# Two token streams through the cross-attention and expert stages that follow the local layers, with the expert gate applied behind the down products

## What was changed

The end of the local layers and the stages L2X, L2F and L3X are put on one list of steps per engine (END), in which a step is a stream (0 or 1) with a stage (x for L2X, g for the norm and gate of the mixture, h for spreading the gate, m and w for the mixture, y for L3X); 22, 23 and 24 with a capital letter are the old steps of the last units. Each stage is cut to 256 tokens, so the mixture issues 64 up and 64 down products of 256 columns. ScalarE copies the eight spread gate rows into ARENA; down products sum the four chunks of one expert in one of two banks, and VectorE multiplies that sum by the gate and adds it to X, once per expert. The up products use two PSUM banks in place of four, and a down product follows its up product by 4 steps in place of 18. The last layer's mixture uses the same functions. Expert weights are loaded in halves, at other points. In the first stage (L0X), the transposes and value products are grouped by four, and eight filler matmuls are added.

```diff
+            for t in range(NT + 1):
+                if t < NT:
+                    for m in range(4):
+                        l0x_turn(pe, t, m)
+                if t == 0:
                     l0x_score(pe, 3, 1)
-                if i >= 2:
-                    l0x_pv(pe, (i - 2) // 4, (i - 2) % 4)
-                if i == 11:
+                else:
+                    for m in range(4):
+                        l0x_pv(pe, t - 1, m)
+                if t == NT - 1:
                     l0x_out(pe, 0)
             l1x_keys_tensor(pe)
+            keep_warm(pe, 3, bank=5)
             l0x_out(pe, 1)
+            keep_warm(pe, 5, bank=5)
 
...
+        END = {
+            "pe": "0x0 23T1 0x1 23C0 0x2 23T2 0x3 23T3 0x4 23C1 0x5 0x6 0x7 0g0 24F0 0g1 0g2 24F1 0g3 24F2 0m0 0m1 24F3 0m2 24F4 "
+                  "0m3 0m4 0m5 0g4 0m6 24F5 24F6 0m7 0h0 0h1 24F7 0h2 0m8 0m9 0h3 1x0 0m10 1x1 0h4 0m11 1x2 0m12 0m13 1x3 0m14 1x4 "
+                  "0m15 0m16 1x5 0m17 1x6 0m18 0m19 0m20 1x7 0m21 0m22 0m23 1g0 0m24 1g1 0m25 0m26 0m27 0m28 1g2 0m29 1g3 0m30 0m31 "
+                  "0m32 0m33 0m34 0m35 1m0 1m1 1m2 1m3 1g4 1m4 1m5 1m6 1m7 1h0 1h1 1m8 1m9 1h2 1m10 1h3 1h4 1m11 1m12 1m13 0y0 1m14 "
+                  "1m15 1m16 1m17 1m18 1m19 1m20 1m21 1m22 1m23 1m24 1m25 1m26 0y1 1m27 1m28 0y2 1m29 0y4 1m30 1m31 1m32 1m33 0y5 "
+                  "1m34 0y6 1m35 1y0 1y1 1y2 1y4 1y5 1y6",
+            "act": "23X3 0x0 23T1 23T2 23T3 22D1 0x1 0x2 23D0 0x3 23D1 0g0 24F1 0g1 0m0 24F3 0m1 0m2 0m3 0m4 24F4 0m5 0m6 24F5 24F6 "
+                   "0h0 0h1 0m7 0h2 0m8 0m9 1x0 0h3 0m10 0m11 0m12 0m13 0m14 1x1 0m15 1x2 0m16 0m17 1x3 0m18 0m19 0m20 0m21 0m22 "
+                   "0m23 1g0 0m24 0m25 0m26 0m27 0m28 0m29 1g1 0m30 0m31 1m0 1m1 1m2 1m3 1m4 1m5 1m6 1m7 1h0 1m8 1m9 1h1 1h2 1m10 "
+                   "1h3 1m11 1m12 1m13 1m14 1m15 1m16 1m17 1m18 1m19 1m20 1m21 1m22 1m23 0y0 1m24 1m25 1m26 1m27 1m28 1m29 0y1 1m30 "
+                   "0y2 1m31 1y0 1y1 1y2",
+            "dve": "23P0 23P1 23P2 23P3 22F0 22F2 22S1 22F3 22S2 22E0 22F4 22E1 22F5 0v0 22F6 22S3 22E2 22E3 23S0 22F7 23S1 0z0 23E0 "
+                   "23S2 23E1 23S3 23E2 23E3 0x0 0x1 0x2 0x3 0x4 0x5 0g0 24F0 0g1 0g2 24F2 24F3 0g3 24F4 0g4 24F5 24F6 24F7 1z0 1x0 "
+                   "0h0 0w0 1x1 0w1 1x2 1x3 0w2 1x4 1x5 0w3 0w4 1g0 1g1 0w5 1g2 1g3 0w6 1g4 0w7 1h0 1w0 1w1 1w2 1w3 1w4 0y0 1w5 0y1 "
+                   "0y3 0y4 1w6 0y5 1w7 1y0 1y1 1y3 1y4 1y5",
+            "pool": "0x0 0v0 0g0 0s0 24F2 1x0 0s1 0s2 0s3 1g0 0s4 0y0 0s5 0s6 1y0 0s7",
+        }
...
+        def steps(engine):
+            for i in range(-2, UNITS // 2 - 1):
                 for step in ORDER[engine].split():
-                    u, what, n = 2 * i + int(step[0]), step[1], int(step[2:] or 0)
-                    if what == "F":
...
+        def through_units(engine, attend, project, feed, tail):
+            for u, what, n in steps(engine):
+                if what.islower():
+                    tail(u, what, n)
+                elif what == "F":
+                    if 0 <= u // 2 - 1 < UNITS // 2:
+                        feed(u // 2 - 1, n)
+                elif 0 <= u < UNITS:
+                    (project if what in "PNRK" else attend)(u, what, n)
...
-            through_units("dve", attend, lambda u, what, n: l1f_project_vector(dve, u, what, n), lambda i, n: l1f_ff_vector(dve, i, n))
-            dve.wait_ge(p_y, 2 * DEPTH * NS + 1)
-            for b in range(NS):
-                for rows, y in channels(b):
-                    ins = dve.tensor_tensor(X[rows, b * TS:(b + 1) * TS], X[rows, b * TS:(b + 1) * TS], y, ALU.add)
...
+        def cross_tensor(pe, k, b, n):
+            j, ln, o = 2 * k + b, (LN_L2X, LN_L3X)[k][b], b * TS
+            A, B = CROSS_BANKS[k, b]
+            if n == 0:
+                pe.wait_ge(x_done, (X_L1F, X_L2F)[k][b])
...
+            elif what == "h" and n < NE // 2:
+                if n < 2:
+                    pe.wait_ge(m_gt, 6 * k + 6)
+                else:
+                    pe.wait_ge(m_all, 4 * k + n - 1)
+                for i in range(2):
+                    mm = pe.matmul(PS[:, (A, B)[n % 2], i * TS:(i + 1) * TS], G_SEL[:, 2 * n + i:2 * n + i + 1].to_broadcast([P, P]), d["GB"],
+                                   start=True, stop=True)
+                mm.then_inc(m_bc, 1)
+            elif what == "h":
+
+                pe.wait_ge(m_all, 4 * k + 3)
+                pe.matmul(PS[:, A, 0:TS], M_B2[:, s, :], d["GT"][0:NE, :], start=True, stop=True).then_inc(m_bc, 1)
+            else:
+                if n < NM:
+                    e, c, g = n // NC, n % NC, k * NM + n
+                    if n == 0 and k == 0:
+                        pe.wait_ge(p_max, 8 * UNITS)
+                    if n % (NM // 2) == 0:
+                        pe.wait_ge(moe_w[2 * n // NM], 32 * (s + 1))
+                    if n == 0 and not s:
+                        pe.wait_ge(ln_out, LN_L2F[k] + 1)
+                    if g >= 2:
+                        pe.wait_ge(m_act, g - 1)
+                    pe.matmul(PS[:, Z_BANKS[g % 2], 0:TS], M_W1[:, e, c, :], src, start=True, stop=True).then_inc(m_z, 1)
+                i = n - LAG
+                if i >= 0:
+                    e, c, g = i // NC, i % NC, k * NM + i
+                    if g == 0:
+                        pe.wait_ge(p_pte, 4 * UNITS)
+                    if c == 0 and e >= 2:
+                        pe.wait_ge(m_acc, 16 * k + 2 * (e - 2) + 2)
+                    elif c == 0 and k:
+                        pe.wait_ge(m_acc, 16 * (k - 1) + 2 * (e + NE - 2) + 2)
+                    pe.wait_ge(m_act, g + 1)
+                    pe.matmul(PS[:, ACC_BANKS[e % 2], 0:TS], M_W2[:, e, c, :], M_H[g % NH_RING], start=c == 0, stop=c == NC - 1).then_inc(m_down, 1)
+
...
+                act.activation(G_ALL[k % 2][:, 2 * n:2 * n + 2, :], PS[:, (A, B)[n % 2], :].rearrange("p (e n) -> p e n", e=2),
+                               ACT.Copy).then_inc(m_all, 1)
+            else:
+                e, c, g = n // NC, n % NC, k * NM + n
+                act.wait_ge(m_z, g + 1)
+                if g >= NH_RING:
+                    act.wait_ge(m_down, g - NH_RING + 1)
+                act.activation(M_H[g % NH_RING], PS[:, Z_BANKS[g % 2], 0:TS], ACT.Relu if s else ACT.Gelu,
+                               bias=M_B1[:, s, e, c:c + 1]).then_inc(m_act, 1)
...
+            elif what == "h":
+
+                dve.wait_ge(m_bc, 5 * k + 5)
+                dve.tensor_tensor(dst, base, PS[:, A, 0:TS], ALU.add).then_inc(m_acc, 1)
+            else:
+                dve.wait_ge(m_down, k * NM + (n + 1) * NC)
+                dve.wait_ge(m_all, 4 * k + n // 2 + 1)
+                dve.tensor_tensor(M_T[n % 2], G_ALL[k % 2][:, n, :], PS[:, ACC_BANKS[n % 2], 0:TS], ALU.mult).then_inc(m_acc, 1)
+                dve.wait_ge(m_acc, 16 * k + 2 * n + 2)
+                ins = dve.tensor_tensor(dst, dst, M_T[n % 2], ALU.add)
+                ins.then_inc(m_acc if n < NE - 1 else h_r if s else x_done, 1)
+
...
@@ -1627,7 +1748,13 @@
             pe.wait_ge(h_r, 1)
             ln2_tensor(pe, LN_N1, H_XR, TQ)
             pe.wait_ge(h_n1, 1)
-            moe_tensor(pe, 1, 1, G3, H_N1, TQ)
+            moe_tensor(pe, 2, "g", 3)
+            for j in range(NM + LAG):
+                moe_tensor(pe, 2, "m", j)
+                if j == 5:
+                    moe_tensor(pe, 2, "g", 4)
+                if 7 <= j < 12:
+                    moe_tensor(pe, 2, "h", j - 7)
             pe.wait_ge(h_r, 2)
...
             for dst, name in ((CONVW, "L3F_conv"), (WQKV3, "L3F_wqkv"), (WO3, "L3F_wo"), (B3, "L3F_b"), (BV3, "L3F_bv")):
                 sp.dma_start(dst, a[name]).then_inc(l3_loaded, 16)
-            sp.wait_ge(x_done, 6)
-            sp.dma_start(M_W1, a["L3F_w1"]).then_inc(moe_w, 16)
-            sp.dma_start(M_W2, a["L3F_w2"]).then_inc(moe_w, 16)
-
-            sp.wait_ge(x_done, 8)
+
+            def load_experts(layer, part):
+                r = slice(part * NE // 2, (part + 1) * NE // 2)
+                sp.dma_start(M_W1[:, r, :, :], a[layer + "_w1"][:, r, :, :]).then_inc(moe_w[part], 16)
+                sp.dma_start(M_W2[:, r, :, :], a[layer + "_w2"][:, r, :, :]).then_inc(moe_w[part], 16)
+
+
+            sp.wait_ge(p_pv, 2 * (UNITS - 2))
+            load_experts("L2F", 0)
+            sp.wait_ge(p_pv, 2 * UNITS)
+            load_experts("L2F", 1)
+            sp.wait_ge(m_down, NM + NM // 2)
+            load_experts("L3F", 0)
+            sp.wait_ge(m_down, 2 * NM)
+            load_experts("L3F", 1)
+
```

More of the change, by code:

```diff
@@ L200, in build @@
         LN_L0X, LN_L0F, LN_L1X, LN_L1F, LN_BLOCKS = 0, 2, 4, 6, 8
-        LN_L2X, LN_L2F, LN_L3X, LN_L3F, LN_N1, LN_N2 = range(LN_BLOCKS + DEPTH * NS, LN_BLOCKS + DEPTH * NS + 12, 2)
+        LN_L2X, LN_L2F, LN_L3X = [[LN_BLOCKS + DEPTH * NS + k for k in ks] for ks in ((-1, 2), (0, 3), (4, 5))]
+        LN_L3F, LN_N1, LN_N2 = range(LN_BLOCKS + DEPTH * NS + 6, LN_BLOCKS + DEPTH * NS + 12, 2)
```

(211 more changed lines are left out.)

440 lines of the change are left out of this document (156 added, 284 removed).

## What the kernel has to compute

```python
x = x + L1_ffn(LN(x))                  # six local-attention layers, shown only by name
x = x + L2_xattn(LN(x), ctx)           # q = LN(x) Wq + bq, 77 keys and values from ctx, Wo
x = x + L2_moe(LN(x))
x = x + L3_xattn(LN(x), ctx, mask)     # scores = x ctx^T * sqrt(128) + mask * -1e9; no projections
x = x + L3_ffn(LN(x))                  # conv, self-attention, LN, dense mixture, LN
def L2_moe(x):
    p = softmax(x @ Wg + bg)                            # [512, 8]
    v, i = top_k(p, 2); v = v / sum(v)
    w = onehot(i, 8) weighted by v                      # [512, 8]
    h = gelu(einsum('sd,edf->sef', x, W1) + b1)         # e = 8, f = 512
    y = einsum('sef,efd->sed', h, W2) + b2
    return einsum('sed,se->sd', y, w)
```

## Where the time went without the edit

| what | before |
|---|---|
| time, median of 3 runs | 900.78 us (898.74 to 902.63) |
| profiled execution: its time, and its span | 901.31 us, 899.5 us |
| TensorE busy over the span | 800.6 us (89%) |
| VectorE, ScalarE, GpSimd busy | 592.1, 507.8, 387.2 us |
| granted TensorE clock, 650 to 655 us | 0.50 |
| granted TensorE clock, 665 to 680 us | 0.61 |
| granted TensorE clock, 680 to 700 us | 0.76 |
| granted TensorE clock, 700 to 720 us | 0.69 |
| granted TensorE clock, 720 to 860 us | 1.00 |
| TensorE busy, 640 to 665 us | 16.63 of 25 us |
| TensorE busy, 665 to 680 us | 10.44 of 15 us |

### Profiler output for the unedited kernel

One profiled execution on the slowest core, in us unless ns is written; L12 is line 12 of the kernel. 1 busy time (PEld: TensorE's weight loads), 2 busy tenths in 40 slices (PEclk: granted clock), 3 DMA queues, 4 the chain that ended last, 5 costly groups with the idle time before them and its releaser, 6 DMA issues.

```text
span 899.5 us, 18319 instructions; the slowest of 8 cores (888.4 to 899.5 us)
## 1 busy us (share of the span) xinstructions
PE 800.6 (89%) x7165; PEld 515.1 (57%) x7174; DVE 592.1 (66%) x1176; ACT 507.8 (56%) x911; POOL 387.2 (43%) x480
## 2 busy tenths in 40 slices
PE   7689987799989899999899898999768999988998
PEld 5364373356556555656565665556647644653487
DVE  1738765588878878787888788787512244347544
ACT  1426413477777777777777777777521352126552
POOL 3225414665757566665657575666306000000000
PEclk9879999799999999999999999999876699999999
DMA  7400000121113112210311221111106000500000
GB/s 214 140 1 1 0 2 0 36 71 54 25 49 83 54 48 55 77 55 25 107 55 25 57 75 54 49 49 37 42 1 207 1 0 1 186 2 2 1 0 7
DMA packets 20976, 43.78 MB, mean 49 GB/s; under 512 B 7613, under 2 KB 10780, under 8 KB 19996
## 3 DMA queue, kind: packets, MB, share of 16 engines
q1 hardware_dynamic: 20892, 42.62, 16.4%
HBM read 31.47 MB, written 0.13 MB: 35 GB/s over the span
## 4 chain that ended last, share of the span: by engine, by line
PE 51%; DVE 23%; issue 9%; ACT 7%; POOL 6%; DMA 2%; SPq 1%; DVEq 0%; POOLq 0%; ACTq 0%
PE PS L972 7%; DVE ARENA L1147 6%; PE PS L161 5%; PE PS L1431 5%; PE PS L1426 5%; PE PS L952 5%; POOL ARENA L1224 2%; PE PS L1008 2%; DVE ARENA L1150 2%; PE PS L935 2%; PE PS L1009 2%; POOL ARENA L1217 2%; DMA BANDS<-c_bands 2%; PE PS L981 2%; PE PS L129 2%
## 5 line engine op out<-in xcount | busy, mean ns | idle before, releaser
L1217 POOL TENSOR_TENSOR ARENA<-ARENA 128x256 f32<-128x256 f32 x192 | 135.5, 730 | 87.6 <-DVE ARENA L1147 87.5
L972 PE MATMUL PS<-WQKV,Y 128*128 128x512 f32 x288 | 152.2, 630 | 11.1 <-DVE ARENA L1147 6.4
L145 POOL TENSOR_TENSOR LN_R<-LN_S,NHALF 128x2 f32<-128x2 f32 (+1 forms) x32 | 22.1, 698 | 283.1 <-DVE LN_S L140 283.0
L1147 DVE TENSOR_TENSOR ARENA<-PS,ARENA 128x1024 f32<-128x1024 f32 x96 | 117.1, 1220 | 9.6 <-ACT ARENA L1065 9.2
L1205 POOL TENSOR_TENSOR ARENA<-ARENA 128x384 f32<-128x384 f32 x96 | 78.5, 829 | 58.3 <-DVE ARENA L1110 58.3
L1224 POOL TENSOR_TENSOR ARENA<-ARENA 128x512 f32<-128x512 f32 x96 | 98.6, 1053 | 1.9 <-ACT ARENA L1058 0.6
L1065 ACT ACTIVATE ARENA<-PS 128x512 f32<-128x512 f32 x96 | 57.3, 597 | 61.4 <-PE PS L972 61.4
L972 PEld LDWEIGHTS PS<-WQKV,Y 128*128 128x128 f32 x288 | 47.2, 191 | 50.6 <-issue 22.5
L981 PE MATMUL PS<-IDF,ARENA 128*128 128x128 f32 x384 | 59.3, 288 | 12.2 <-ACT ARENA L1079 8.1
L1028 ACT ACTIVATE ARENA<-PS 128x512 f32<-128x512 f32 x96 | 57.6, 600 | 22.2 <-PE PS L935 22.2
L1108 DVE TENSOR_REDUCE ARENA<-ARENA 128x4 f32<-128x384 f32 x96 | 52.1, 543 | 20.8 <-ACT ARENA L1023 20.6
(11 more groups left out here) (337 smaller groups left out, 1538.1 us busy)
## 6 DMA issues: line engine op xcount, KB each, us to landing
WQKV<-L1F_qkv SPq DMA_DIRECT2D x12, 768.0 KB, 5.1
MOEW<-MOEW SPq DMA_DIRECT2D x36, 256.0 KB, 3.4
MOEW<-L2F_w SPq DMA_DIRECT2D x2, 2048.0 KB, 12.3
MOEW<-L3F_w SPq DMA_DIRECT2D x2, 2048.0 KB, 13.2
WO<-L1F_wo SPq DMA_DIRECT2D x6, 512.0 KB
W<-L1F_w SPq DMA_DIRECT2D x6, 341.0 KB
MOEW<-MOEW SPq DMA_DIRECT2D x12, 128.0 KB, 3.2
MOEW<-L0F_g SPq DMA_DIRECT2D x1, 1024.0 KB, 7.5
```

Of the source, the lines that this page charges most:

```text
L972: pe.matmul(PS[:, proj_bank(p), :], tokens(i % NS)[:, t * P:(t + 1) * P], W_QKV[:, g, q, :], start=True, stop=True).then_inc(p_proj, 1)
L1147: dve.tensor_tensor(L_T12[p % 2].rearrange("p k (h d) -> p k h d", h=8), raw, both, ALU.mult).then_inc(p_t12, 1)
L1217: ins = pool.tensor_tensor(qk[:, :, v, :], t1[:, :, v, :], t2[:, :, 1 - v, :], ALU.add)
```

## Expected

TensorE's products bound the mixture, 55 us at full clock; only waiting around them could go. L3X would end at 751 instead of 785.7 us, 35 less, net 34 after small costs: 867 us, range 854 to 882.

## Measured

The edit saved 2.9% of the run time.

| | before | after |
|---|---|---|
| time, median | 901.70 us (4 runs) | 876.15 us, ratio 0.9708 (0.9662 to 0.9754) |
| profiled execution: its time, its span | 901.31, 899.5 us | 875.80, 874.0 us |
| a second measurement | 901.83 us (7 runs) | 873.39 us, ratio 0.9672 (0.9654 to 0.9690) |

The account below looks back on a forecast made before the run.

Parts of the forecast that it names:

- The mixture's products cost the same when cut to 256 columns: Mixture L2F: 64 products of 512 columns need 55 us at full clock; cutting them to 256 columns leaves that sum alone.
- The last output projection slips: Local tail: stream 0's 12 us L2X chain puts the last WO projection near 662, stream 1's X near 683, not 676.5.
- From there, 68 us to the end of L3X: Stream 1's X near 683, its mixture from near 709 to 741, L3X's end at 751 us against 785.7 before.
- the 28 steps that were left of stream 0's mixture: Stream 0's mixture: about 8 of 36 steps done by stream 1's X; the other 28 need about 21 us.
- Stream 1's L3X stays exposed with 10 us: End of the merged stretch: stream 1's L3X is not overlapped, 10 us where 13 were measured for 512 tokens.
- The last layer gains nothing and ends with one more operation: Last layer's mixture: no gain from the change, and one more VectorE operation at its end.
- The regrouped first stage costs 1 to 2 us: First stage L0X: regrouping its work may cost 1 to 2 us.
- The way to the other side: Merged stretch: streams wait for each other, clock 0.7, products 79 us, tail 10 later, near 908 us; slower: chance 0.03.

## Afterwards

### Why the prediction was right on the whole, and where its terms were off

The prediction said 867 us, range 854 to 882, 34 us less; measured are 876.15 and, in a second measurement, 873.39 us, 25.6 and 28.4 us less. The main cause is the one it named, overlap. Before, the cross-attentions and the mixture between the local layers and the last one stood in series behind the local layers, with TensorE's clock at 0.61 to 0.76 from 665 to 720 us; the change runs stream 0 inside the local tail and stream 1 inside stream 0's mixture. In three kernels with 256-token halves that differ in the order of their steps alone (all of them with VectorE's wait for late constants moved behind the attention), no overlap at all takes 921.3 us, overlap of the two streams alone 898.8 us, and overlap with the local tail too 867.7 us. Against these 53.6 us of overlap stands the price of the halves: one after the other, with the changed mixture, the stretch from the third stage to the end is 784.0 us long instead of 753.3, 31 us more, 3.7 of them in the last layer.

That the time fell inside the range was in part luck. The start gained 6.3 and 9.4 us for a reason that the prediction did not have, and the stretches behind it lost more than it allowed for. If all of that gain reaches the end, the same change without it would have taken some 882.5 us by an estimate from these figures, at the very edge of the range.

- **The mixture's products cost the same when cut to 256 columns.** Held: a product takes 0.43 us in the chain after, where one of 512 columns took 0.86. First before, then after:

```profile
731.20 0.86 PE PS L1431 x2
```

```profile
696.67 0.43 PE PS L1497 x2
```

- **The last output projection slips, as stream 0's cross-attention stands ahead of it, and X of stream 1 comes 6.5 us later, near 683 us.** The order did what was said, and the projection started at 660.4 us where 662 was forecast, but the size was off: X was complete at 684.4 us from a start that was 6 us earlier, and counted from the end of the third stage the slip is 10.0 and 11.3 us in the two profiles (medians of the cores). A second cause took part: a step on VectorE's list waits for ten small loads issued just before, and holds the feed-forward work behind it, VectorE standing still for 5.5 us. With this step alone moved behind the attention, the slip was 7.8 us and the ratio 0.9608 instead of 0.9672, some 5 us. The forecast was also short by its own figures: the 22.5 us that lay before between the start of that projection and X give 684.5 from 662, not 683. I had read the list, and not asked when those loads land.
- **From there, 68 us to the end of L3X, where 109 us were measured before.** It took 73.5 us on the profiled core. Stream 1's mixture started at 713.5 us, 29 us after its X where 26 were forecast, and ended at 748.6 us, 35 us later where 32 were forecast. The sum had 21 us for the 28 steps that were left of stream 0's mixture; at 0.43 us a product, 24 steps of two products and 4 of one need 22.4. And the chain shows two table loads on ScalarE as it goes back from Exp to GELU, and steps in which the two up-product banks make TensorE wait for ScalarE, neither of which was in the sum:

```profile
693.29 1.28 ACT L1528 ACT_TABLE_LOAD   x1
...
744.29 1.28 ACT L1528 ACT_TABLE_LOAD   x1
```

- **Stream 1's L3X stays exposed with 10 us.** Held: 9.3 us.
- **The last layer gains nothing and ends with one more operation.** It takes 3.2 us more on the median core (115.0 against 111.8). Its mixture is the larger part: 31.7 us from the gate's logits to the last sum before, 34.0 us after, on the slowest cores.
- **The regrouped first stage costs 1 to 2 us.** Wrong, and the largest miss: the start gained 6.3 and 9.4 us in the two profiles. The prediction left out that the diff moves a VectorE step that waits for the band table. Before, this load of 15.3 us held the first softmax shift until 26.8 us; after, it began at 19.9 us. With that step put back alone, the first stage ended at 57.7 us again, as before. And in the changed kernel the sign of the grouping was wrong: with grouping and its eight filler matmuls undone, the time rose by 6.8 us, from 873.4 to 880.2, TensorE's granted clock from 45 to 60 us standing at 0.73 instead of 0.98 (medians of the cores). The two hang together: with the band table's wait in place, the interleaved loop of the kernel before ran at 1.00 and the grouping gained nothing up to the end of the stage.
- **The way to the other side, both streams waiting for each other at a clock of 0.7.** It did not come: in the kernel after, the clock was 1.00 from 675 to 730 us. One of its terms did: the tail slipped by the 10 us that it had.

Here is where the last layer's mixture loses, in the chain of waits after (L1497 up, L1508 down products, L1596 the gate's multiply, L1598 the add):

```profile
834.63 0.64 PE PS L1497 x2
...
835.30 0.48 ACT ARENA L1528
...
835.82 0.71 PE PS L1497 x2
...
836.56 0.48 ACT ARENA L1528
...
847.12 0.42 DVE ARENA L1596
...
847.58 0.70 PE PS L1508 x2
...
866.45 0.43 DVE ARENA L1596
...
866.90 0.43 DVE ARENA L1598
```

Before, the same start was 16 records of up products in one piece, and one operation stood at the end:

```profile
862.45 3.65 PE PS L1431 x16
...
892.46 0.43 DVE ARENA L1772
```

After, with two banks for the up products and a down product four steps behind its up product, TensorE waits for ScalarE twice and for the first gate's multiply once, and two operations stand at the end. That the banks and the distance are the reason is read from the chain; no run changed them alone.

### What to carry to other kernels

Running a second stream inside another's gaps fills them, and TensorE's clock was higher where they were filled (0.91 and 1.00 instead of 0.67 and 0.50); how the gain divides between the two was not measured. But cutting stages in two costs a second chain: have the overlap first, since the halves in series, with what else the change does to the mixture, lost 31 us here. In a fixed list per engine, every wait holds all that stands behind it; for each wait on a load that a diff moves, ask when the load lands and what follows it in the list. When the work is grouped differently, or a wait ahead of it goes, read TensorE's granted clock of the stretch and don't judge by the number of waits alone. And when a forecast comes out, compare it mark by mark: here a gain that nobody had forecast hid losses of like size.

### What the runs showed of the hardware that was not expected

In the first stage, interleaved transposes and value products ran at half clock almost without a pause: with the grouping undone, TensorE was busy 15.85 of 16 us (36 to 52 us, slowest core) at a granted clock of 0.50. The same loop in the kernel before, where VectorE's wait for the band table stood ahead of it, ran at 1.00 from 42 to 54 us (seven of the eight cores), busy 10.72 of 12 us, with four transposes taking 0.59 us instead of 1.07. A high busy share therefore doesn't show that the clock is up, and the same instructions can run at either level; what decides it here is open. The same code up to the third stage ended there at 129.1 to 133.7 us in five profiles, medians of eight cores: differences under about 4 us at one mark of single profiles say little by themselves.
